# Sorting the edges by class in each partition, and letting ranks, counts and scatter run over the kept columns only

### Which function is being tuned?

```python
x = x + pooled(ln(x))          # per image: corr = x3 @ x3.T / F, each row sorted, 256 ranks of 4096 taken
t = t + ffn(ln(t))             # graph attention scores, then 4 experts, the best 2 of 4 weighted
# the graph part, 1048576 edges + one loop per token
e     = leaky_relu(a_src[src] + a_dst[dst])
e_max = segment_max(e, dst);  ee = exp(e - e_max[dst])
alpha = ee / (segment_sum(ee, dst)[dst] + 1e-16)
agg   = segment_sum(h[src] * alpha, dst)
'edge_index': jax.random.randint(ks[6], (2, N_EDGES), 0, 16 * 4096, jnp.int32)
```

### What does the change do?

In `prepare` the first loop on VectorE no longer counts. It builds one 32-bit key for each edge, class + 2 in the top bits (`KEY_AT` is bit 22) and the word below, into an array of 128 x 8192 (`edge_keys_i`). All dropped edges have one class, the highest. The keys, read as floats, are then sorted by 55 stages of a merging network (`EDGE_STAGES`), two `tensor_tensor` each (max and min) over up to 4096 elements per partition, plus a copy in 9 of them. Runs of 8 neighbours (`RUNS`) move together: the network sorts 8 interleaved lists of 1024 edges in each partition, so afterwards wanted edges lie in the first columns, then counted, then dropped ones. The stages are written out between the statistics and the normalisation of the 32 turns, one or two to a turn.

Then VectorE finds how far the fullest list reaches (`least`, `below`, `reach`), once for wanted-or-counted and once for wanted edges; TensorE turns the partitions' numbers into a row, and three loop bounds go to `rounds_i`. Counting the classes (512 columns a turn), the supers of `rank` (256 columns a turn), the stores of the places (256 columns a turn, in pieces of 128) and the scatter on GpSimd (256 columns a turn) are loops with these bounds. In the reference's inputs the fullest list holds 306 wanted-or-counted and 88 wanted edges, so the bounds are 5 turns of counting, 10 of `rank` and the places, and 3 of the scatter: 2560, 2560 and 768 columns, where it was 8192. The words are stored by one DMA of 4 MB at the end of `prepare`.

```diff
@@ constants
+RUNS = 8
+KEY_AT = 1 << 22
+DROPPED = 2 * TILES
+ALL_BELOW = 4.0
+WANTED_BELOW = 2.0 ** -62
+EDGE_STAGES = [(RUNS << n, RUNS << k) for n in range((ECOLS // RUNS).bit_length() - 1) for k in range(n, -1, -1)]
@@ prepare, VectorE, the loop over chunks of edges
-                    nc.vector.tensor_scalar(hi4, code, 3, None, ALU.logical_shift_right)
-                    nc.vector.tensor_scalar(hi_all[:, bass.ds(k * ECHUNK, ECHUNK)], code, 512.0, None, ALU.min)
-                    t.then(nc.vector.tensor_scalar(lo3, code, 7, None, ALU.bitwise_and))
-                    for u in range(SUBS):
...
+                    t.then(nc.vector.tensor_tensor(code, code, beyond, ALU.max))
+
+                    t.then(nc.vector.tensor_scalar(code, code, float(DROPPED), 2.0, ALU.min, ALU.add))
+                    t.then(nc.vector.tensor_scalar(code, code, float(KEY_AT), None, ALU.mult))
+                    nc.vector.tensor_tensor(edge_keys_i[1][:, bass.ds(k * ECHUNK, ECHUNK)], code, word,
+                                            ALU.bitwise_or).then_inc(edges_read, 1)
+                    dve.wait_ge(edges_read, k + 1)
@@ prepare, VectorE, one stage of the sort
+            def edge_stage(s):
+
+                p, k = EDGE_STAGES[s]
...
+                if 2 * k == p:
+                    from_, to = (v.rearrange("p (n m w) -> p n m w", m=4, w=k)[:, :, 0::3, :]
+                                 for v in (edge_keys[first % 2], edge_keys[(first + 1) % 2]))
+                    nc.vector.tensor_copy(to, from_).then_inc(edge_idle, 1)
+                hi_in, lo_in = compared(source, p, k)
+                hi_out, lo_out = compared(target, p, k)
+                nc.vector.tensor_tensor(lo_out, hi_in, lo_in, ALU.max)
+                nc.vector.tensor_tensor(hi_out, hi_in, lo_in, ALU.min).then_inc(edge_sorted, 1)
...
+            for k in range(2 * N_X):
+                statistics(k)
+                for s in range(k * len(EDGE_STAGES) // (2 * N_X), (k + 1) * len(EDGE_STAGES) // (2 * N_X)):
+                    edge_stage(s)
+                normalise(k)
...
+            t.then(nc.vector.tensor_reduce(least, edge_keys[0].rearrange("p (j r) -> p j r", r=RUNS), AX.X, ALU.min))
+            for n, bound in enumerate((ALL_BELOW, WANTED_BELOW)):
+                last = nc.vector.tensor_scalar(below[:, n, :], least, bound, None, ALU.is_lt)
+            t.then(last)
+            nc.vector.tensor_reduce(reach, below, AX.X, ALU.add).then_inc(reach_ready, 1)
+            dve.wait_ge(reach_turned, 1)
...
+            rounds = dve.value_load(b.rounds_i[0:1, 2:3], min_val=1, max_val=ECOLS // ECHUNK)
+            with dve.Fori(0, rounds) as k:
...
+            for n in range(4):
+                cols = slice(n * 2048, (n + 1) * 2048)
+                nc.vector.tensor_scalar(part[0], edge_keys_i[0][:, cols], 22, None, ALU.logical_shift_right)
+                t.then(nc.vector.tensor_scalar(part[1], edge_keys_i[0][:, cols], P - 1, None, ALU.bitwise_and))
+                nc.vector.tensor_scalar(hi_all[:, cols], part[0], -2.0, None, ALU.add)
+                t.then(nc.vector.tensor_scalar(low_all[:, cols], part[1], 1.0, None, ALU.add))
+            nc.vector.tensor_scalar(edge_keys_i[0], edge_keys_i[0], KEY_AT - 1, None, ALU.bitwise_and).then_inc(
@@ prepare, SyncE, at the end
+            sp.wait_ge(words_made, 1)
+            sp.dma_start(b.words_d[:, :], edge_keys_i[0]).then_inc(word_out, 16)
+            sp.wait_ge(word_out, 16)
@@ rank (the same bound on TensorE, ScalarE and SyncE)
+            rounds = dve.value_load(b.rounds_i[0:1, 0:1], min_val=1, max_val=SUPERS // 2)
-            with dve.Fori(0, SUPERS // 2) as i:
+            with dve.Fori(0, rounds) as i:
@@ rank, VectorE, the places
+            with dve.Fori(0, rounds) as i:
+                for s in range(2):
+                    k = i * 2 + s
+                    v = places[:, bass.ds(k * SUPER, SUPER)]
+                    Tally(dve, place_step, base=k).then(
+                        nc.vector.tensor_scalar(over[:, s, :], v, BIG, 2.0 * BIG, ALU.is_lt, ALU.mult))
+                    dve.wait_ge(place_out[s], i * 16)
+                    nc.vector.scalar_tensor_tensor(place_i[:, s, :], v, -BIG, over[:, s, :], ALU.add,
+                                                   ALU.add).then_inc(place_made, 1)
@@ pool_rows, GpSimd
-            with pool.Fori(0, ECOLS // SCAT // 2) as i:
+            rounds = pool.value_load(b.rounds_i[0:1, 1:2], min_val=1, max_val=ECOLS // SCAT // 2)
+            with pool.Fori(0, rounds) as i:
```

More of the change, by code:

```diff
@@ L576, in prepare @@
     words = carve(at + 2048, [2, ECHUNK], I32)
+    edge_keys = [carve(14336, [ECOLS]), carve(HI_AT, [ECOLS])]
+    edge_keys_i = [carve(14336, [ECOLS], I32), carve(HI_AT, [ECOLS], I32)]
+    least = carve(HI_AT, [ECOLS // RUNS])
+    below = carve(HI_AT + 1024, [2, ECOLS // RUNS])
+    reach = carve(HI_AT + 3072, [2])
+    reach_f = carve(HI_AT + 3074, [4])
+    part = [carve(0, [2048], I32), carve(2048, [2048], I32)]
     hi4 = carve(at + 3072, [ECHUNK], I32)
@@ new lines, in statistics @@
+            def statistics(k):
+                s = k % 2
+                t = Tally(dve, dve_step, base=k * X_STEPS + x_base)
+                dve.wait_ge(x_in[s], (k // 2 + 1) * 16)
+                for q in range(4):
+                    last = nc.vector.bn_stats(stat[:, q, :], xs[s][:, q, :])
+                t.then(last)
+                dve.sem_inc(b.settled[0], 1)
+                for q in range(4):
+                    last = nc.vector.bn_aggr(mv[:, s, q, :], stat[:, q, :])
+                t.then(last)
+                nc.vector.tensor_scalar(var, mv[:, s, :, 1], LN_C_EPS, None, ALU.add).then_inc(stats_ready, 1)
@@ new lines, in _ @@
+            for n, bound in enumerate((ALL_BELOW, WANTED_BELOW)):
+                last = nc.vector.tensor_scalar(below[:, n, :], least, bound, None, ALU.is_lt)
+            t.then(last)
+            nc.vector.tensor_reduce(reach, below, AX.X, ALU.add).then_inc(reach_ready, 1)
+            dve.wait_ge(reach_turned, 1)
+            t.then(nc.vector.tensor_reduce(reach[0:1, :], psum[0:1, 0, 0:2 * P].rearrange("p (n c) -> p n c", n=2), AX.X,
+                                           ALU.max))
+            nc.vector.tensor_scalar(reach_f[0:1, 0:2], reach[0:1, :], 31.0, 32.0, ALU.add, ALU.max)
@@ L762, in _ @@
                     last.then_inc(turned, 1)
+            pe.wait_ge(turned_copied, 2 * N_X)
+            pe.wait_ge(reach_ready, 1)
+            for n in range(2):
+                last = nc.tensor.matmul(psum[0:1, 0, n * P:(n + 1) * P], reach[:, n:n + 1], b.ident, start=True,
+                                        stop=True)
+            last.then_inc(reach_turned, 1)
+            pe.wait_ge(rounds_ready, 1)
+            rounds = pe.value_load(b.rounds_i[0:1, 2:3], min_val=1, max_val=ECOLS // ECHUNK)
+            with pe.Fori(0, rounds) as k:
+                pe.wait_ge(counted, k)
+                for u in range(SUBS):
+                    pe.wait_ge(hot_ready, k * SUBS + u + 1)
+                    l16 = hot16[u % 2].rearrange("p j b -> p (j b)")
+                    l8 = hot8[u % 2].rearrange("p j b -> p (j b)")
+                    for g in range(8):
+                        last = nc.tensor.matmul(psum[:, 0, 0:64], l16[:, g * 128:g * 128 + 128],
+                                                l8[:, g * 64:g * 64 + 64], start=(u == 0 and g == 0),
+                                                stop=(u == SUBS - 1 and g == 7))
+                    last.then_inc(hot_used, 1)
         @block.scalar
```

177 lines of the change are left out of this document (89 added, 88 removed).

### What did one profiled run look like?

How to read it: one execution, slowest core, us unless ns; L and a number is a source line. 1 busy time by engine, 2 the same in 40 slices (tenths; PEclk the granted TensorE clock), 3 DMA queues, 4 the chain that set the end, 5 groups by cost and what they waited for, 6 DMA issues and landing times. The chain is left out here.

```text
span 30706.0 us, 514061 instructions
## 1 busy us (share of the span) xinstructions
PE 26132.4 (85%) x182003; PEld 12435.8 (40%) x182004; DVE 27866.9 (91%) x31378; ACT 20334.5 (66%) x30319; POOL 19826.0 (65%) x9076
## 2 busy tenths in 40 slices
PE   3888889989999999999999999989999999982473
PEld 2555543333333333333333333333333333332473
DVE  6888858999999999999999999999999999996435
ACT  1777777767767767767776776767777777763720
POOL 0000007898888888888888888888888898402610
PEclk8999999999999999999999999999999999996655
DMA  2000000000000000000000000000000000000104
GB/s 93 2 2 2 2 19 4 7 7 7 7 7 7 12 7 7 7 7 7 7 12 7 7 7 7 7 6 7 13 7 7 7 6 7 7 5 13 15 11 136
DMA packets 651242, 393.57 MB, mean 13 GB/s; under 512 B 425132, under 2 KB 604336, under 8 KB 646448
## 3 DMA queue, kind: packets, MB, share of 16 engines
q1 hardware_dynamic: 338034, 311.42, 3.2%
q0 software_dynamic: 290304, 22.40, 1.1%
q10 hardware_dynamic: 20288, 25.70, 0.2%
HBM read 196.49 MB, written 162.34 MB: 12 GB/s over the span
## 5 line engine op out<-in xcount | busy, mean ns | idle before, releaser
L1584 POOL DMA_INDIRECT sorted_d<-word_s,place_s x8192 | 18974.3, 2316 | 2642.8 <-issue 2476.8
L1496 ACT ACTIVATE z<-psum 128x1024 f32<-128x1024 f32 x10089 | 10181.7, 1054 | 2004.0 <-PE psum L1223 1258.5
L1395 DVE TENSOR_TENSOR arena<-arena 128x1024 f32<-128x1024 f32 (+16 forms) x5760 | 10843.3, 1883 | 442.8 <-ACT arena L1492 397.0
L1396 DVE TENSOR_TENSOR arena<-arena 128x1024 f32<-128x1024 f32 (+16 forms) x5760 | 10837.1, 1881 | 0.0
L1223 PE MATMUL psum<-z,net 64*64 64x512 f32 x72504 | 9163.8, 601 | 140.3 <-ACT z L1496 111.2
L1496 ACT ACTIVATE cst<-psum 128x1024 f32<-128x1024 f32 x5015 | 5303.4, 1058 | 979.2 <-PE psum L1223 635.0
L1223 PE MATMUL psum<-cst,net 64*64 64x512 f32 x36040 | 4826.4, 602 | 77.9 <-ACT cst L1496 51.0
L1223 PEld LDWEIGHTS psum<-z,net 64*64 64x64 f32 x72504 | 2425.6, 131 | 5275.3 <-issue 5178.5
L1216 PE MATMUL psum<-rows,arena 128*128 128x256 f32 x8192 | 2017.6, 402 | 1629.4 <-ACT arena L1492 1597.1
L1578 POOL DMA_DIRECT2D word_s<-words_d x64 | 37.5, 586 | 4830.5 <-ACT cst L1496 4702.1
L1038 ACT ACTIVATE arena<-cst,arena 128x128 bf16<-128x128 f32 x8320 | 2632.8, 389 | 610.1 <-PE psum L966 513.4
(11 more groups left out here) (231 smaller groups left out, 23519.1 us busy)
## 6 DMA issues: line engine op xcount, KB each, us to landing
sorted_d<-word_s,place_s POOLq DMA_INDIRECT x8192
y_d<-ys SPq DMA_DIRECT2D x256, 256.0 KB
arena<-y_d SPq DMA_DIRECT2D x64, 1024.0 KB, 5.5
arena<-in_x SPq DMA_DIRECT2D x34, 512.0 KB, 5.1
x<-in_x SPq DMA_DIRECT2D x65, 256.0 KB
xnt_d<-arena SPq DMA_DIRECT2D x32, 512.0 KB, 3.1
hk_d<-arena SPq DMA_DIRECT2D x32, 512.0 KB, 4.3
arena<-hk_d SPq DMA_DIRECT2D x4, 4096.0 KB
```

Source lines behind the costliest of these rows:

```text
L1395: nc.vector.tensor_tensor(hi_out, hi_in, lo_in, ALU.max)
L1396: return nc.vector.tensor_tensor(lo_out, hi_in, lo_in, ALU.min)
L1496: last = nc.scalar.activation(flat, bank, ACT.Abs)
L1584: pool.indirect_dma_start(out=b.sorted_d[:, :], out_offset=bass.IndirectOffsetOnAxis(ap=place_s[:, s, j:j + 1], axis=0), in_=word_s[:, s, ...
```

### What were the times without the change?

| | |
|---|---|
| median of 3 runs | 30449.06 us (30445.2 to 30454.49) |
| span of the profiled execution | 30706.0 us; no other time of that execution is given, so its span stands for its own time |
| busy share | PE 85%, PEld 40%, DVE 91%, ACT 66%, POOL 65% |
| DMA queues | 16 engines busy 3.2% (queue 1), 1.1% (GpSimd's), 13 GB/s on the mean |
| instructions | 514061, of them 9076 on POOL |

### What was expected?

Four stages without overlap: VectorE instructions bound edges, transfers the rows, the number of supers `rank`, VectorE's compares the pair loop. +170 - 2427 + 1 + 15 = -2241 takes 30706 to 28465; times 0.9916 is 28227 us, range 28100 to 28420.

### Faster or slower?

The edit saved 7.7% of the run time.

| | before | after |
|---|---|---|
| median | 30451.78 us (30445.2 to 30456.51, 4 runs) | 28110.97 us (28101.46 to 28116.73, 4 runs) |
| span of the profiled execution | 30706.0 us | 28111.1 us |
| instructions | 514061 | 430839 |
| POOL busy | 65% | 10% |

The ratio is 0.9232, 95% interval 0.9219 to 0.9245: 2341 us faster. The forecast was 28227, the range 28100 to 28420. The sign, the mechanism and the range held; the time lies 116 us under the forecast and 11 us above the low end of the range. Unlike before, the profiled span and the median are the same to 0.2 us.

A forecast was written before the change was run, and what follows sets the result against it.

The forecast's parts named there:

- edges: First loop of `prepare`, building keys without one-hot forms and count: 121 us, where it was 353.
- rows and sort: Normalising the rows of x with sort stages between: 142 + 435 + 17 = 594 us, where the rows were 335.
- rival 2: Pair loop gets faster without GpSimd's scatter beside it, by up to 194 us of VectorE idle time: 28035 us; chance 0.04.
- The sort: 55 stages on VectorE among the rows, at the pair loop's compare rate of 1.043 ns an element: 435 us.
- Rank: `rank` stage: 44 supers less at 55.16 us each, whatever the data are: -2427 us.
- the landmarks "near 2090" and 2480: Sign in the changed profile: the pair loop's first compare stands near 2090 + 393 = 2480 us.
- The count, "5 turns of 14.9 + 2.1": Class count behind the rows, exposed: 5 turns of 17.0 us, 85 us.
- The places, "a turn takes 3.0": Stores of places after `rank`: 10 turns of two 64 KB pieces, 34 us, +15 us; bounds 24 and 64.
- The store of 4 MB and the meeting, "15" and "4": End of `prepare`: storing the words takes 15 us, the meeting of the engines 4.
- From span to median, "0.9916 of the profiled span": Whole kernel: profiled span 28465 times 0.9916 gives 28227 us; 28208 if the 257 us are a fixed addition.
- Scatter: GpSimd beside the pair loop: 768 columns instead of 8192, some 1.8 ms instead of 19 ms, costed at nothing.
- Rival 3: Loop bounds stay near 32 turns, so `rank` saves nothing: +439 us, 30884; chance 0.02.

### Why was the prediction right, and where its sum was off?

Against the profile of before with its odd 257 us taken out (30706 - 257 = 30449), the forecast's -2241 gives 28208; the profile after has 28111, 97 us less. The terms one by one (us):

| term | prediction | profile after |
|---|---|---|
| edges | 121 | 115.1 |
| rows and sort | 594 | 587.6 |
| reach | 17 | 15.8 (728.1 to 743.9) |
| count | 85 | 33.8 |
| parts | 23 | 23.7 |
| store of the words and meeting | 19 | 12.4 |
| `rank` starts at | 884 | 813.9 |
| `rank` to the pair loop's first load | 3595 - 2427 + 1 + 15 = 1184 | 1168.6 |
| front end of the first pair | 393 | 382.1 |
| compares of the pair loop, first to last start | 23272 | 23280 |
| from there to the end of the span | 2476 | 2466 |

- **The range held by luck.** The prediction gave its own terms some 40 us and the step from span to median 20, which reaches down to 28167 only; the rest, down to 28100, was room for half of rival 2. The pair loop did not get faster. What filled that room was a count bounded by another number, which stood on no list of what was uncertain.
- **What bounds the kernel**: right. Four stages in a row, the pair loop set by VectorE; with and without the scatter it takes the same time to 1 us.
- **The sort**: right to a microsecond in the sum (435), since the rate of the pair loop's compares carried over to forms twice as long and to blocks of 8 and 4. Waits for the rows' loads that are left: 17 us forecast, 15.9 in the trace.
- **Rank**: right, and it is the whole of the gain: 44 x 55.16 = 2427 us, against a net of 2341. But the landmarks "near 2090" and 2480 for the pair loop do not follow from the prediction's own terms: 884 + 1184 = 2068, and 393 more are 2461. The sum of the forecast does not use them. Measured are 1982.5 and 2364.6.
- **The count, "5 turns of 14.9 + 2.1"**: wrong. The duration of a turn was right (17.0), the number of turns wrong: I took the bound of `rank` for it, where the text of the change has the reach of the wanted edges. 51 us of the 97.
- **The places, "a turn takes 3.0"**: too dear. 2.06 us, since a store of 64 KB lands after 1.5 and not after the 2.0 of a store of 256 KB. The nearest row was an upper bound there. The low end, 2.0, has the right number but not for its reason: the stores are not hidden, 18 of 20 are waited for. The Trainium skill (DMA: Bandwidth & Descriptors, Anatomy of one DMA — SWDGE (gpsimd) path) has about 2.0 us for the fixed part alone, measured on GpSimd's queue; on SyncE's queue the trace has 1.5 for the whole store, so here the measurement decides.
- **The store of 4 MB and the meeting, "15" and "4"**: 12.4 for both together; the store alone lands after 11.1 us. The pair of loads that I took for it held 256 KB more and a wait for the second one.
- **From span to median, "0.9916 of the profiled span"**: wrong as a factor. The difference was an addition in one stage of one execution, which a factor carries over to a span where it isn't. 28465 x 0.9916 = 28227 against 28465 - 257 = 28208: 19 us. The prediction named the second reading and took the first.
- **Scatter**: right in the time: 1.0005 without it. The Trainium skill (SBUF — State Buffer, Who interferes with whom) has a VectorE instruction with two SBUF inputs contend with a GpSimd instruction that reads SBUF. It adds that in a probe `tensor_tensor` did not stall DMAs, and infers that it takes only the pair's read interface while descriptor generation needs the write interface. The prediction gave the first half alone and drew a faster pair loop from it; the runs agree with the second half, the compares being as long beside the scatter as without. Only a part of the copies, which the page lets contend, is longer beside it: 712 against 688 ns.
- **Rival 3**: its sign holds, its price was 62 us too dear. At full bounds the kernel is 377 us slower than before; the prediction had 439 in the profile's time. About half of the 62 us are the places (66 us for 64 pieces where it had 96), and 20 are the terms ahead of `rank`, which starts at 1051 instead of 1071.

The remaining errors (edges 6, rows 6, the first pair's front end 11, the end 10) make the time shorter than forecast, the compares of the pair loop (9) longer. The front end goes with the change, though nothing in its stage was touched: 393, 402 and 394 us in the three profiles of kernels without the sort, 382 to 386 in the seven with it, full bounds included. The prediction took it as unchanged; what sets it stays open.

### What carries over to other kernels?

Where a pass walks over columns at a fixed price whatever they hold (here 55 us for 128), a sort by whether a column is wanted pays as soon as it costs less than the turns it takes away. Here the sort itself takes 265 us of elapsed time, with all that goes with it 377 us, and takes away turns worth some 2720. An estimate from these runs puts break-even near 29 of 32 turns (377 us too many at 32, some 121 back for each turn less: 110.3 of `rank`, 2.1 of the places, 8.5 of the count if its bound falls too). Put such a sort where its engine waits for transfers, and check the claim by undoing each in turn: forcing the bounds back to full, and running the sort by itself. Before a span is turned into a median by a factor, look in a second profile at which stage holds the difference.

### What did the runs show that I had not expected?

- One profiled execution was some 240 us longer than the slowest timed run (30706 against 30468), all of it in one stage (1276 against 1020 us), with the other stages in place. A second profile shows it.
- GpSimd's indirect DMAs take it as long whether few or most of their writes are valid: median 1.86 us a column when 1 in 16 was valid, 1.85 us (line 1690) when 2 in 3 are.
- A stage that nobody touched, the first pair's front end, takes 393 to 402 us in the kernels without the sort and 382 to 386 in those with it.
